# The last layer normalisation of a model tower, done by chunks of tokens

**Profiler page.** One profiled execution on the slowest core, in us unless ns is written; L12 is line 12 of the kernel. 1 busy time (PEld: TensorE's weight loads), 2 busy tenths in 40 slices (PEclk: granted clock), 3 DMA queues, 4 the chain that ended last, 5 costly groups with the idle time before them and its releaser, 6 DMA issues.

```text
span 1016.5 us, 13228 instructions
## 1 busy us (share of the span) xinstructions
PE 794.8 (78%) x3959; PEld 553.5 (54%) x3960; DVE 676.0 (67%) x1251; ACT 594.8 (59%) x1163; POOL 635.0 (62%) x586
## 2 busy tenths in 40 slices
PE   1648888851559990799999999999999999349993
PEld 1212222231559980476767777677777676245662
DVE  5368999968736645576667676666666762557776
ACT  3446666642424422467776777777767678238882
POOL 7105666610766616278888888989888889405662
PEclk9978999976659975699999999999999999659996
DMA  3600000057010000000000000000000000000000
GB/s 26 138 0 1 0 1 1 1 74 117 19 56 17 15 16 16 1 1 1 1 2 1 1 1 2 1 1 1 1 1 2 0 2 1 0 0 1 1 1 21
DMA packets 32154, 13.74 MB, mean 14 GB/s; under 512 B 27154, under 2 KB 30359, under 8 KB 32090
## 3 DMA queue, kind: packets, MB, share of 16 engines
q1 hardware_dynamic: 30554, 11.29, 5.9%
q0 software_dynamic: 1536, 1.67, 1.3%
HBM read 9.52 MB, written 3.44 MB: 13 GB/s over the span
## 4 chain that ended last, share of the span: by engine, by line
PE 55%; POOL 15%; DVE 15%; ACT 7%; issue 5%; DMA 2%; POOLq 0%; SPq 0%; ACTq 0%; DVEq 0%
POOL arena L652 7%; PE ps L1026 7%; PE ps L1052 6%; PE ps L1071 5%; PE ps L955 5%; PE ps L1053 5%; PE ps L1073 5%; ACT late L1275 3%; PE ps L1162 3%; PE ps L1148 3%; PE ps L936 2%; PE ps L1083 2%; POOL plo L728 2%; POOL slots_x L682 2%; DVE mx L1834 1%
## 5 line engine op out<-in xcount | busy, mean ns | idle before, releaser
L728 POOL TENSOR_TENSOR plo<-arena,phi 128x512 fp32r<-128x512 f32 (+1 forms) x320 | 361.8, 1130 | 68.7 <-ACT arena L1373 32.9
L1834 DVE TENSOR_REDUCE mx<-ps 128x1 f32<-128x512 f32 (+2 forms) x320 | 189.0, 608 | 104.0 <-PE ps L1026 57.5
L1372 ACT ACTIVATE phi<-ps 128x512 fp32r<-128x512 f32 (+1 forms) x320 | 173.1, 541 | 124.8 <-PE ps L1053 76.0
L1373 ACT ACTIVATE arena<-ps 128x512 f32<-128x512 f32 (+1 forms) x320 | 172.2, 538 | 0.0
L652 POOL TENSOR_TENSOR arena<-arena,late 128x512 f32<-128x512 f32 x64 | 81.1, 1268 | 97.8 <-DVE arena L1588 66.2
L1052 PE MATMUL ps<-qk 128*128 128x512 f32 (+1 forms) x320 | 126.4, 395 | 1.9 <-DVE qk L1848 1.9
L1071 PE MATMUL ps<-phi,vx 128*128 128x512 f32 (+1 forms) x320 | 125.4, 392 | 0.0
L1026 PE MATMUL ps<-qk 128*128 128x512 f32 (+2 forms) x320 | 122.2, 397 | 1.4 <-DVE qk L1825 1.4
L1073 PE MATMUL ps<-plo,vx 128*128 128x512 f32 (+1 forms) x320 | 118.3, 370 | 2.7 <-POOL plo L728 2.5
L1053 PE MATMUL ps<-qk 128*128 128x512 f32 (+1 forms) x320 | 117.3, 367 | 0.0
L854 PE MATMUL ps<-arena,ident 128*128 128x512 f32 x128 | 72.3, 647 | 21.7 <-POOL arena L652 21.6
(11 more groups left out here) (354 smaller groups left out, 1561.1 us busy)
## 6 DMA issues: line engine op xcount, KB each, us to landing
w2a_raw<-in_L_ffn_w2s SPq DMA_DIRECT2D x7, 512.0 KB, 9.2
w<-in_L_ffn_w SPq DMA_DIRECT2D x3, 512.0 KB
slots_x<-arena SPq DMA_DIRECT2D x4, 304.0 KB, 3.1
arena<-slots_x SPq DMA_DIRECT2D x1, 912.0 KB, 4.6
w2a_raw<-in_L_ffn_w2s SPq DMA_DIRECT2D x2, 256.0 KB, 6.5
slots_y<-sq SPq DMA_DIRECT2D x4, 128.0 KB, 2.3
slots_y<-xn SPq DMA_DIRECT2D x4, 128.0 KB, 2.4
out_h<-xn SPq DMA_DIRECT2D x1, 512.0 KB, 3.8
```

Of the source, the lines that this page charges most:

```text
L728: pool.tensor_tensor(plo[:, g % RING, lo:BANK], pt[:, g % RING, lo:BANK], phi[:, g % RING, lo:BANK].bitcast(F32), ALU.subtract).then_inc(s ...
L1372: act.activation(phi[:, g % RING, lo:BANK], ps[:, 3 + g % 2, lo:BANK], ACT.Exp)
L1373: act.activation(pt[:, g % RING, lo:BANK], ps[:, 3 + g % 2, lo:BANK], ACT.Exp).then_inc(s_ex, 1)
L1834: dve.tensor_reduce(mx[:, n % 2, r, jc:jc + 1], ps[:, g % 3, 0:w], AX_X, ALU.max).then_inc(s_mxd, 1)
```

**Timings so far.**

| what | us |
|---|---|
| median of 3 runs (1012.29 to 1018.91) | 1016.67 |
| profiled execution, own time | 1018.24 |
| profiled execution, span of the trace | 1016.5 |
| TensorE busy, of the span | 794.8 (78%) |
| VectorE busy, of the span | 676.0 (67%) |
| GpSimd busy, of the span | 635.0 (62%) |
| ScalarE busy, of the span | 594.8 (59%) |

**Reference program.**

```python
def _L1_ffn_ref(x, gate_w, gate_b, w1, b1, w2, b2, gamma, beta):
    gate_logits = x @ gate_w + gate_b
    topk_vals, topk_idx = jax.lax.top_k(gate_logits, K)
    topk_w = jax.nn.softmax(topk_vals, axis=-1)
    h = jax.nn.relu(jnp.einsum('bsh,ehf->bsef', x, w1) + b1)
    expert_out = jnp.einsum('bsef,efh->bseh', h, w2) + b2
    sel = jnp.take_along_axis(expert_out, topk_idx[:, :, :, None], axis=2)
    moe = jnp.sum(topk_w[..., None] * sel, axis=2)
    y = x + moe
    mu = jnp.mean(y, axis=-1, keepdims=True)
    var = jnp.var(y, axis=-1, keepdims=True)
    return (y - mu) / jnp.sqrt(var + EPS) * gamma + beta
...
h = h + _L1_ffn_ref(_layernorm(h, axis=-1), ...)
```

**Change tried.** The normalisation of chunks 0, 1 and 2 is put into the expert loop, one chunk behind. When chunk c has been added (step 11 of chunk c+1), VectorE sums it over the features for the mean; GpSimd subtracts the mean and squares after its work for expert 13; in the next chunk VectorE sums the squares (step 2), ScalarE takes the square root (step 3), VectorE inverts it (step 5), and GpSimd multiplies by it (step 6) and by gamma, and adds the residual (step 8). The addition of beta to the residual goes to GpSimd ahead of the loop, in one operation of 128x1024. Chunk 2's variance, square root and last three GpSimd operations come behind the loop; chunk 3 is normalised by VectorE alone as before, on 128x256. The result is stored in four transfers of 128 KB. ScalarE's table for the square root is loaded ahead of the loop instead of behind it.

```diff
-            sp.wait_ge(s_fin, 1)
-            sp.dma_start(out.rearrange("b (c p) d -> p (b c) d", p=P), xn[:, :, :]).then_inc(s_out, 16)
-            sp.wait_ge(s_out, 16)
+            for c in range(NCH):
+                if c < NCH - 1:
+                    sp.wait_ge(s_finc, c + 1)
+                else:
+                    sp.wait_ge(s_fin, 1)
+                tiles = chunk_tiles(c)
+                sp.dma_start(out.rearrange("b (c p) d -> p (b c) d", p=P)[:, tiles, :], xn[:, tiles, :]).then_inc(s_out, 16)
+            sp.wait_ge(s_out, NCH * 16)
...
+            pool.wait_ge(s_xn, 7)
+            pool.tensor_tensor(h3[:, :, :], h3[:, :, :], betb[:, :].unsqueeze(1).to_broadcast([P, NT, E]), ALU.add)\
+                .then_inc(s_hb, 1)
+            pool.wait_ge(s_hb, 1)
+
+            def centre(c):
+
+                tiles = chunk_tiles(c)
+                pool.wait_ge(s_cm, c + 1)
+                st.did(pool.tensor_tensor(cen[:, tiles, :], xn[:, tiles, :], wide_tile(0, tiles), ALU.add))
+                st.after()
+                pool.tensor_tensor(sq[:, tiles, :], cen[:, tiles, :], cen[:, tiles, :], ALU.mult).then_inc(s_cq, 1)
+                pool.wait_ge(s_cq, c + 1)
+
+            def scale_chunk(c):
+                tiles = chunk_tiles(c)
+                pool.wait_ge(s_cr, c + 1)
+                st.did(pool.tensor_tensor(xn[:, tiles, :], cen[:, tiles, :], wide_tile(4, tiles), ALU.mult))
+                st.after()
+
+            def shift_chunk(c):
+                tiles = chunk_tiles(c)
+                st.did(pool.tensor_tensor(xn[:, tiles, :], xn[:, tiles, :], wide_row(gamb), ALU.mult))
+                st.after()
+                pool.tensor_tensor(xn[:, tiles, :], xn[:, tiles, :], h3[:, tiles, :], ALU.add).then_inc(s_finc, 1)
+                pool.wait_ge(s_finc, c + 1)
...
+                c, e = divmod(g, NE)
+                if (c and e == 13) or (c >= 2 and e in (5, 7)):
+                    pool.wait_ge(s_hlp, g // 2 + 1)
+                if c and e == 13:
+                    centre(c - 1)
+                if c >= 2 and e == 5:
+                    scale_chunk(c - 2)
+                if c >= 2 and e == 7:
+                    shift_chunk(c - 2)
+            pool.wait_ge(s_hlp, NCH * NE // 2)
+            scale_chunk(NCH - 2)
+            shift_chunk(NCH - 2)
...
+            table(ACT.Sqrt, 4)
...
+                    if e == 2 and c >= 2:
+                        ln_std(9 + c - 2, chunk_tiles(c - 2))
+            ln_std(11, chunk_tiles(NCH - 2))
             summed(NCH - 1)
-            table(ACT.Sqrt, 4)
-            ln_std(9)
+            ln_std(12, chunk_tiles(NCH - 1))
...
+            def chunk_mean(c):
+                tiles = chunk_tiles(c)
+                dve.wait_ge(s_ya, c + 1 + SEED)
+                st.did(dve.tensor_reduce(stat[:, 0, tiles], xn[:, tiles, :], AX_X, ALU.add))
+                st.after()
+                dve.tensor_scalar(stat[:, 0, tiles], stat[:, 0, tiles], -1.0 / E, None, ALU.mult).then_inc(s_cm, 1)
+
+            def chunk_variance(c):
+                tiles = chunk_tiles(c)
+                dve.wait_ge(s_cq, c + 1)
+                st.did(dve.tensor_reduce(stat[:, 1, tiles], sq[:, tiles, :], AX_X, ALU.add))
+                st.after()
+                dve.tensor_scalar(stat[:, 2, tiles], stat[:, 1, tiles], 1.0 / E, EPS, ALU.mult, ALU.add).then_inc(s_var, 1)
+
+            def chunk_inverse(c):
+                tiles = chunk_tiles(c)
+                dve.wait_ge(s_std, 9 + c + 1)
+                dve.reciprocal(stat[:, 4, tiles], stat[:, 3, tiles]).then_inc(s_cr, 1)
...
                     if e == LAG + 4 and c:
                         add_chunk(c - 1)
+                        chunk_mean(c - 1)
+                    if e == 1 and c >= 2:
+                        chunk_variance(c - 2)
+                    if e == 4 and c >= 2:
+                        chunk_inverse(c - 2)
+            chunk_variance(NCH - 2)
+            chunk_inverse(NCH - 2)
             add_chunk(NCH - 1)
             dve.wait_ge(s_ya, NCH + SEED)
-            layernorm(xn, xn, 9)
+            last = chunk_tiles(NCH - 1)
+            row = lambda t: t[:, :].unsqueeze(1).to_broadcast([P, TPC, E])
+            layernorm(xn, xn, 12, last)
             dve.wait_ge(s_we, N_WE)
-            st.after()
-            st.did(dve.tensor_tensor(xn[:, :, :], xn[:, :, :], gamb[:, :].unsqueeze(1).to_broadcast([P, NT, E]), ALU.mult))
-            st.did(dve.tensor_tensor(h3[:, :, :], h3[:, :, :], betb[:, :].unsqueeze(1).to_broadcast([P, NT, E]), ALU.add))
-            st.after()
-            dve.tensor_tensor(xn[:, :, :], xn[:, :, :], h3[:, :, :], ALU.add).then_inc(s_fin, 1)
+            dve.wait_ge(s_hb, 1)
+            st.after()
+            st.did(dve.tensor_tensor(xn[:, last, :], xn[:, last, :], row(gamb), ALU.mult))
+            st.after()
+            dve.tensor_tensor(xn[:, last, :], xn[:, last, :], h3[:, last, :], ALU.add).then_inc(s_fin, 1)
```

More of the change, by code:

```diff
@@ L474, in tower_kernel @@
         s_ya = sem("moe_added")
-        s_fin = sem("result_ready")
+        s_fin = sem("last_chunk_ready")
+        s_finc = sem("chunk_ready")
+        s_hb = sem("shifted_residual_ready")
+        s_cm = sem("chunk_means")
+        s_cq = sem("chunk_squares")
+        s_cr = sem("chunk_inverse_std")
         s_out = sem("result_stored")
@@ L504, in tower_kernel @@
         LAST_STEP = NS_ALL + LAG_V + 4
+        chunk_tiles = lambda c: slice(c * TPC, (c + 1) * TPC)
         LAG = 6
@@ L750, in _ @@
             pool.tensor_tensor(w2p[:, :, 1, :], w2f, w2p[:, :, 0, :].bitcast(F32), ALU.subtract).then_inc(s_wl, 1)
+            wide_row = lambda t: t[:, :].unsqueeze(1).to_broadcast([P, TPC, E])
+            wide_tile = lambda k, tiles: stat[:, k, tiles].unsqueeze(2).to_broadcast([P, TPC, E])
+            pool.wait_ge(s_wl, 2)
+            pool.wait_ge(s_we, N_WE)
+            pool.wait_ge(s_xn, 7)
[20 more added lines that the diff above has]
+                pool.wait_ge(s_finc, c + 1)
             for g in range(1, NCH * NE, 2):
```

**After the run.** New time over old: 0.9941, so faster.

The changed kernel takes 1011.43 us (median of 14 runs, 1006.87 to 1015.05), the kernel before 1017.35 us in the same runs; the ratio is 0.9941 with a 95% interval of 0.9925 to 0.9957. So it is faster by 0.6%, some 6 us. The profiled execution has a span of 1010.1 us, where that of before had 1016.5.

A forecast was written before the change was run, and what follows sets the result against it. TensorE was taken to pace the expert loop, with VectorE's chain alone behind it for 10.95 us. Gains of 8.1 us less costs of 3.0 gave about 5 us, so 1011.5 us, 8 times in 10 between 1007 and 1016.

The forecast's parts named there:

- a gain of 8.1 us behind the last chunk: Behind the last chunk's addition: narrower operations save 6.8 us and a smaller last store about 1.3.
- costs of 3.0 in the loop: In the expert loop: about 1.5 us for GpSimd's work on chunk 2 and 1.5 us of TensorE stalls.
- A narrower tail: VectorE alone from the last addition to the store: 4.2 us instead of 10.95, a gain of 6.8.
- A smaller last store: End of the span: last store lasts 4.25 us, one of 128 KB landed in 2.4, about 1.3 us gained.
- GpSimd's work for chunk 2 straight on the path: Just ahead of GpSimd's last pair, with TensorE waiting: centring and squaring at half of 1.28 us each, about 1.5 us lost.
- Stalls from VectorE's small operations in the loop: In the loop: a mean and a variance at about 0.65 us each and an inverse at 0.3 stall TensorE 1.5 us.
- The rival, 1029 us: In the loop: stalls cost TensorE its granted clock, some 9 us for each of two chunks; slower by over 1%: 0.04.

**Why the prediction came out right, and which steps were off.**

The prediction was 1011.5 us, measured were 1011.43. Its sum was a gain of 8.1 us behind the last chunk against costs of 3.0 in the loop; the traces give 8.65 against 2.85. The runs bear out both gains and the cost just ahead of the last two multiplications; of the stalls in the loop they show the size and not the engine. The prediction had one term too small against its own figures, left one cost out, and priced its rival from a window that doesn't show it. The main cause of the result is the first gain: the chain behind the last chunk's addition, in which one engine worked alone, fell from 15.65 to 7.0 us, and with its operations made wide again alone the kernel took 1017.41 us, no better than the 1015.74 of the kernel before beside it.

- **A narrower tail, predicted as a gain of 6.8 us: measured 6.79.** From the last addition to the store's issue it took 11.40 us before and 4.61 after. An operation of VectorE took 1.22 us for 128x1024 and 0.42 for 128x256. Making the operations wide again brought back 5.69 us of it; the other 1.10 fit the addition of beta, an operation of 1.22 us on VectorE that now runs on GpSimd ahead of the loop.
- **A smaller last store, predicted as 1.3 us: measured 1.86.** This term was sized too small: the prediction set 4.25 us from issue to the end of the span against 2.4 us to landing, which differ by 1.85, and took 1.3 without a reason. From issue to the end of the span 512 KB took 4.25 us and 128 KB take 2.39. With one store of 512 KB put back alone it took 4.21 again. The Trainium skill's page "DMA: Bandwidth & Descriptors", section "Anatomy of one DMA — SWDGE (gpsimd) path", gives about 2.0 us fixed plus the bytes over 436 GB/s, for transfers issued from GpSimd; the estimate by it is 2.3 us for 128 KB and 3.2 for 512, a gain of 0.9. These stores are issued from SyncE and gained twice that, and the measurement decides.
- **GpSimd's work for chunk 2 straight on the path, predicted as 1.5 us: measured 1.26 to 1.42.** TensorE's wait for GpSimd ahead of its last two multiplications down rose from 0.71 to 2.13 us, which is 1.42. With the two operations put behind expert 9 instead of 13 the last pair came 1.26 us earlier. GpSimd is busy for only 64% of the span, and this cost stands all the same: what counts is that the operations were put ahead of the one result for which the end was waiting.
- **Stalls from VectorE's small operations in the loop, predicted as 1.5 us: about 1.1.** Without any of the new work in the loop it took 2.38 us less to reach the last pair of multiplications, and 1.26 of these belong to the centring. The 1.12 that are left are spread over the loop: some 0.3 to 0.4 us in each of three stretches, from the first chunk's addition to the second, on to the third, and on to the last pair. That they are VectorE's part of the new work, and not GpSimd's or ScalarE's, was argued and not shown.
- **A step that was missing: the table load of the square root, 0.47 us.** The prediction's costs left it out, without a reason. Before, it ran behind the loop, beside TensorE's transposes, and cost nothing. The change puts it just ahead of the loop's first relu, which then starts 1.26 us after the first multiplication up instead of 0.77. The first chunk's addition came 34.49 us after the first multiplication instead of 34.02; without the new work in the loop this delay stayed, and with the table loaded where ScalarE was idle it was gone (34.01). The Trainium skill's page "ScalarE: Activation LUTs", section "What ACT_TABLE_LOAD costs", states about 1283 ns for the load, and the trace agrees with 1.28 us. It adds about 1380 ns of drain for a switch of sets, which this trace does not show: the activation ahead of the load ends at 914.89 us, the load starts at 914.90, and the next activation starts at 916.19, 0.01 us after the load's end. The same page's section "Table sets: the hidden batching unit" says that relu and copy are in every set; the trace agrees here too, for with the square root's table in place no load occurs inside the loop, between its relus, copies and square roots.
- **The rival, 1029 us, in which the stalls take TensorE's granted clock and some 9 us for each of two chunks:** it did not come. In the loop of the changed kernel the granted clock (the last column but two) stayed at 1.00 (2.4 GHz) from 924 to 985 us, with TensorE busy for 60.82 of these 61 us:

```profile
924.00:944.00 20.00, 20.00 (x86) 13.17 (x85) 15.20 (x25) 17.45 (x30) 13.58 (x13) 1.00 0.00 0
944.00:964.00 20.00, 19.91 (x89) 13.26 (x87) 17.02 (x30) 16.68 (x30) 13.23 (x15) 1.00 0.00 1
964.00:985.00 21.00, 20.91 (x94) 13.82 (x92) 17.10 (x30) 17.30 (x31) 16.39 (x18) 1.00 0.03 8
```

Its price was misread as well. The prediction took a window of the kernel before, 905 to 926 us with a clock of 0.75 and 67 matmuls, for the loop's start; but the loop starts at 915.63, halfway through it. In the kernel before the clock was low ahead of the loop and near full in the loop's first microseconds, so no row showed stalls in the loop that cost the clock:

```profile
896.00:915.00 19.00, 6.72 (x39) 6.07 (x39) 13.48 (x72) 3.56 (x7) 1.74 (x1) 0.50 0.00 0
915.00:924.00 9.00, 7.85 (x26) 3.82 (x27) 6.89 (x11) 7.47 (x13) 3.16 (x3) 0.97 0.01 4
```

That the time fell within 0.1 us of the forecast is luck beside a spread of 8 us between runs: two terms were too large, one too small, and one was missing. The forecast gain was 5.2 us from a median of 1016.67, the measured one 5.9 from 1017.35.

**What to carry to other kernels.**

Work that stands alone at the end is worth its full length there, and it shortens with its width, though not in proportion (0.42 us for a quarter of an operation of 1.22): move what does not depend on the last piece into the loop, store it early, and leave only the last piece for the end. In the loop, look not at an engine's busy share but at the result that its next engine is waiting for, above all in the last steps, and put the new operations behind an earlier one; here that was worth 1.26 us. When a table load or another one-time cost is moved, look for the stretch where its engine is idle, not for the nearest line outside the loop.

**What the runs showed of the hardware that was not expected.**

The granted clock at the very end did not follow from the length of TensorE's wait alone; each of these is one execution. In the changed kernel, in the one with a wide tail and in the one with a single store TensorE sat idle for 2.13 us ahead of the last two multiplications down, and they took 0.73 us each time. With the table loaded earlier it sat idle for 2.14 us and the clock fell to one half as they started, which cost 1.36 us in them and the transposes behind them. In the kernel without work in the loop it was idle for only 0.72 us, and its transposes still took 1.32 us instead of 1.10, with a granted clock of 0.72 in the microsecond before the last addition.

The layers ahead of the expert loop ended up to 6.4 us apart (the loop's first multiplication at 909.77 to 916.20 us), in kernels with the same code up to there too (909.77, 915.04, 915.55). The two profiles with the early start had a mean granted clock of 0.906 and 0.908, the others 0.895 to 0.899. What sets this from one execution to the next was not tried.
